# Gate and up products of the last layer as 2x2 blocks in seven products, for two batches at once

**Profiler page.** The page is one execution under the profiler, slowest core; times in us unless marked ns, Lnnn a source line. Parts: engine busy times, 40 slices in busy tenths (PEclk is TensorE's granted clock), DMA queues, the critical chain, the costliest instruction groups (busy, mean ns, idle before and its releaser), DMA issues.

```text
span 1667.0 us, 19087 instructions
## 1 busy us (share of the span) xinstructions
PE 1456.6 (87%) x6123; PEld 926.7 (56%) x6156; DVE 1142.4 (69%) x1722; ACT 968.8 (58%) x1269; POOL 467.9 (28%) x434
## 2 busy tenths in 40 slices
PE   5676579998986799997689999678999999999999
PEld 2222234444442466664544444356788888888887
DVE  6899679999997899995877777976522222222223
ACT  5756499999995799996347787744321121221211
POOL 0000133544430222220044554453231331321211
PEclk9999799999997999998789999989999999999999
DMA  7866642222204998874845454562210110100002
GB/s 283 281 202 209 238 157 67 73 64 70 76 20 122 278 222 209 209 183 145 326 125 179 143 193 138 172 209 81 75 38 1 38 39 1 39 3 36 0 13 89
DMA packets 105493, 210.34 MB, mean 126 GB/s; under 512 B 11508, under 2 KB 28404, under 8 KB 101684
## 3 DMA queue, kind: packets, MB, share of 16 engines
q1 hardware_dynamic: 90500, 173.72, 30.5%
q0 software_dynamic: 14896, 35.40, 9.7%
HBM read 140.13 MB, written 52.17 MB: 115 GB/s over the span
## 4 chain that ended last, share of the span: by engine, by line
PE 46%; DVE 3%; DMA 2%; issue 1%; POOL 1%; ACT 1%; SPq 0%; DVEq 0%; POOLq 0%; ACTq 0%
PE ffn_po L2553 11%; PE ffn_pg L2533 10%; PE ffn_pu L2533 10%; PE moe_psum L1940 8%; PE moe_psum L1961 4%; PE moe_psum L1928 1%; PE moe_psum L1879 1%; PE moe_psum L1951 0%; DMA rows_of_z<-moe_zrow 0%; PE ffn_pg L1680 0%; PE ffn_pu L1680 0%; DVE up_front L1615 0%; DMA in_part<-expert_out,moe_source 0%; DVE up_front L1652 0%; PE ffn_po L1622 0%
## 5 line engine op out<-in xcount | busy, mean ns | idle before, releaser
L2618 DVE SCALAR_TENSOR_TENSOR up_front<-ffn_pu,ffn_up_scale,up_front 128x512 f32<-128x512 f32 x64 | 47.9, 750 | 279.2 <-PE ffn_pu L2533 271.8
L2462 ACT ACTIVATE up_front<-ffn_pg,ffn_gate_chunk 128x512 f32<-128x512 f32 x64 | 43.7, 688 | 313.3 <-PE ffn_pg L2533 313.3
L2506 POOL TENSOR_TENSOR ffn_hl<-up_front,ffn_hh 128x512 fp32r<-128x512 f32 x64 | 83.1, 1301 | 373.9 <-ACT ffn_hh L2469 373.9
L2628 DVE SCALAR_TENSOR_TENSOR x<-ffn_po,ffn_out_scale,x 128x512 f32<-128x512 f32 x128 | 95.5, 750 | 74.5 <-PE ffn_po L2553 74.5
L2553 PE MATMUL ffn_po<-ffn_hh,ffn_wh 128*128 128x512 f32 x256 | 101.7, 397 | 6.3 <-POOL ffn_hl L2506 6.3
L2533 PE MATMUL ffn_pg<-zhi,ffn_wh 128*128 128x512 f32 x256 | 102.6, 401 | 0.0
L2553 PE MATMUL ffn_po<-ffn_hh,ffn_wl 128*128 128x512 f32 x256 | 101.1, 395 | 0.0
L2533 PE MATMUL ffn_pu<-zhi,ffn_wh 128*128 128x512 f32 x256 | 101.0, 395 | 0.0
L2553 PE MATMUL ffn_po<-ffn_hl,ffn_wh 128*128 128x512 f32 x256 | 100.6, 393 | 0.0
L2533 PE MATMUL ffn_pg<-zhi,ffn_wl 128*128 128x512 f32 x256 | 100.4, 392 | 0.0
L2533 PE MATMUL ffn_pu<-zhi,ffn_wl 128*128 128x512 f32 x256 | 100.4, 392 | 0.0
(11 more groups left out here) (355 smaller groups left out, 3952.7 us busy)
## 6 DMA issues: line engine op xcount, KB each, us to landing
wkv_k<-in_fside SPq DMA_DIRECT2D x64, 256.0 KB, 4.4
ratio<-wkv_fn SPq DMA_DIRECT2D x64, 256.0 KB, 3.0
wkv_ek<-exp_k SPq DMA_DIRECT2D x48, 256.0 KB, 3.2
wkv_ekv<-exp_k_times_v SPq DMA_DIRECT2D x48, 256.0 KB, 4.1
expert_out<-moe_eo SPq DMA_DIRECT2D x39, 256.0 KB
up_front<-in_gated SPq DMA_DIRECT2D x8, 1024.0 KB, 5.0
x<-in_x SPq DMA_DIRECT2D x4, 1024.0 KB, 7.1
down_first_a<-in_down_raw SPq DMA_DIRECT2D x16, 256.0 KB, 2.8
```

The lines of the kernel that those rows point to most:

```text
L2462: eng.activation(hf[t], p_g[t][:, :], ACT.Silu, scale=scale).then_inc(*E(f"silu{t}").inc)
L2506: eng.tensor_tensor(hl[t][slot % 2][:, :], hf[t], hh[t][slot % 2][:, :].bitcast(F32), ALU.subtract).then_inc(*E(f"hl{t}").inc)
L2618: eng.scalar_tensor_tensor(hf[t], p_u[t][:, :], scale, hf[t], ALU.mult, ALU.mult).then_inc(*E(f"h{t}").inc)
L2628: eng.scalar_tensor_tensor(x[:, o, :], p_o[:, o, :], out_s[:, o:o + 1], x[:, o, :], ALU.mult, ALU.add).then_inc(*E("x").inc)
```

**Old kernel.**

| | before |
|---|---|
| time, runs | 1668.80, 1675.23 and 3835.56 us, median 1675.23 |
| span of the profiled execution | 1667.0 us |
| PE busy | 1456.6 us (87%) |
| DVE busy | 1142.4 us (69%) |
| ACT busy | 968.8 us (58%) |
| POOL busy | 467.9 us (28%) |

**Reference program.**

```python
xh = fwht(z * SU_ug)                       # 512 channels, Hadamard transform
gate, up = xh @ W_gate.T, xh @ W_up.T      # 512 -> 2048 each, times Wscale_ug
h = silu(gate) * up * SU_dp                # 2048
y = h @ W_down_transformed.T               # 2048 -> 512, times Wscale_dp
x = x + y                                  # residual
```

**Change tried.** For two batches at once, gate and up of one tile of 128 hidden units are a 2x2 block matrix (gate and up by the halves of the channels, A) times a 2x2 block matrix (halves of the channels by two batches, B). The change forms the result from seven block products instead of eight (Winograd's form of Strassen's scheme). Four of the seven weight blocks are sums or differences, S1 to S4, made on GpSimd (`mix`); four of the blocks of the input are sums, T1 to T4, made once for a pair of batches; five additions per tile on VectorE and one copy on ScalarE (`seed`) put the results together. One product is 6 matmuls of the same shape as before, so a tile for two batches takes 42 instead of 48.

The loop now runs over 2 pairs of batches x 8 chunks, 16 steps; in the first (n = 0) the eight products stay as they were, with 96 matmuls. The weights are loaded and split once for each pair, that is twice in all; gate and up of a tile have one buffer for their high and one for their low parts, of seven blocks of 256 columns. The input of the second pair is made at n = 3 to 6, among the products of the first. The raw copy of the transformed input is kept (`z_raw`) for the sums. The down products keep their number and shape.

```diff
-WCOLS = 2 * GU + DN
+BLOCK = 2 * P
+S2, A11, S1, S4, S3, A12, A22 = range(7)
+A21 = S1
+B11, B21, B22, T3, T2, T1, T4 = range(7)
+B12 = 7
+SUMS_AS_MADE = (T1, T2, T3, T4)
...
 UP_AHEAD = CT * EXPERTS // 8
...
+    N = 2 * NCHUNK
+    SWAPPED = (NCHUNK - 1, N - 1)
...
+    def z_raw(self, eng, i, m):
+        if i < 2:
+            eng.wait_ge(*self.E("z_low").at(CT * i + m))
+        eng.wait_ge(*self.E("turned").at(CT * i + m))
+        eng.activation(self.transformed(i, AS_MADE[m]), self.bank_turned(CT * i + m), ACT.Copy).then_inc(*self.E("zraw").inc)
...
+    def sum_of(self, eng, q, kind):
+
+        a, b, op = {T1: (B12, B11, ALU.subtract), T2: (B22, T1, ALU.subtract), T3: (B22, B12, ALU.subtract), T4: (B21, T2, ALU.subtract)}[kind]
...
+            def high(n, t):
+                eng.wait_ge(*start.raw_in[t].at(2 * n + 1))
+                if n == 1:
+                    eng.wait_ge(*plain_done(1, t, "up"))
+                elif n >= 2:
+                    eng.wait_ge(*part_done("p4", of(n - 1, t)))
+                if n:
+                    eng.wait_ge(*E("mix").at(8 * (n - 1) + 4 * t + 3))
+                for at in pieces(n):
+                    eng.activation(wh[t][:, at], start.raw[t][:, at], ACT.Copy).then_inc(*w_hi[t].inc)
...
+            def low(n, t):
+                for piece, at in enumerate(pieces(n)):
+                    eng.wait_ge(*w_hi[t].at(2 * n + piece))
+                    mid = at.start + 2 * BLOCK
+                    sooner, rest = slice(at.start, mid), slice(mid, at.stop)
+                    eng.tensor_tensor(wl[t][:, sooner], start.raw[t][:, sooner], wh[t][:, sooner].bitcast(F32), ALU.subtract)
+                    eng.tensor_tensor(wl[t][:, rest], start.raw[t][:, rest], wh[t][:, rest].bitcast(F32), ALU.subtract).then_inc(*w_lo[t].inc)
+
+            def mix(n, t):
+                slot = lambda k: start.raw[t][:, k * BLOCK:(k + 1) * BLOCK]
+                eng.wait_ge(*start.raw_in[t].at(2 * n + 1))
+                eng.tensor_tensor(slot(S3), slot(A11), slot(A21), ALU.subtract).then_inc(*E("mix").inc)
+                eng.tensor_tensor(slot(S1), slot(A21), slot(A22), ALU.add).then_inc(*E("mix").inc)
+                eng.wait_ge(*E("mix").at(8 * (n - 1) + 4 * t + 1))
+                eng.tensor_tensor(slot(S2), slot(S1), slot(A11), ALU.subtract).then_inc(*E("mix").inc)
+                eng.wait_ge(*E("mix").at(8 * (n - 1) + 4 * t + 2))
+                eng.tensor_tensor(slot(S4), slot(A12), slot(S2), ALU.subtract).then_inc(*E("mix").inc)
...
+            for n in range(2, N):
+                if n == NCHUNK:
...
+                else:
+                    low_h(n - 1, 1, 1)
+                    low_h(n - 1, 0, 1)
+                    low(n, 1)
+                if n == SWAPPED[0]:
...
+                    low(n + 1, 0)
+                    for kind in ON_POOL:
+                        inp.low_of_on_pool(eng, kind)
+                    mix(n + 1, 1)
+                    low(n + 1, 1)
+                    low_h(n, 0, 0)
...
+                else:
+                    low(n + 1, 0)
...
+                    mix(n + 1, 1)
+                    low_h(n, 0, 0)
+                    low_h(n, 1, 0)
+                    if n + 2 < N:
+                        mix(n + 2, 0)
+                    low_down(n)
...
+            def product(bank, t, w, z, first=True):
+
+                n = 0
+                for k in range(2):
+                    rows = slice(w * BLOCK + k * P, w * BLOCK + (k + 1) * P)
+                    cols = slice(k * TIME, (k + 1) * TIME)
+                    for part, of_z in ((wh, zh), (wh, zl), (wl, zh)):
+                        done = eng.matmul(bank, part[t][:, rows], of_z[:, z, cols], start=first and n == 0, stop=n == 5, skip_group_check=not first)
+                        n += 1
+                return done
...
+            def group(n, t):
+
+                g = of(n, t)
...
+                eng.wait_ge(*w_lo[t].at(2 * n))
+                if g == 0:
+                    eng.wait_ge(*inp.E("zraw").at(2 * CT - 1))
+                    eng.wait_ge(*inp.E("z_low").at(2 * CT - 1))
+                else:
+                    eng.wait_ge(*sum_done("u4", g - 1))
+                renewed(T2)
+                product(near, t, S2, T2).then_inc(*E("part").inc)
+                if g:
+                    eng.wait_ge(*silu_done((g - 1) // 2 + 1, 0, (g - 1) % 2))
+                renewed(B11)
+                product(banks[1], t, A11, B11).then_inc(*E("part").inc)
+                if g:
+                    eng.wait_ge(*sum_done("c12", g - 1))
+                renewed(T1)
+                product(far, t, S1, T1).then_inc(*E("part").inc)
+                eng.wait_ge(*w_lo[t].at(2 * n + 1))
+                if g:
+                    eng.wait_ge(*sum_done("c21", g - 1))
+                renewed(T3)
+                product(banks[3], t, S3, T3).then_inc(*E("part").inc)
+                eng.wait_ge(*E("seed").at(g))
+                renewed(B22)
+                product(near, t, S4, B22).then_inc(*E("part").inc)
+                renewed(B21)
+                eng.wait_ge(*sum_done("u2", g))
+                product(banks[1], t, A12, B21, first=False).then_inc(*E("part").inc)
+                eng.wait_ge(*sum_done("c22", g))
+                renewed(T4)
+                product(banks[3], t, A22, T4, first=False).then_inc(*E("part").inc)
...
+                group(1, b)
+            for n in range(2, N):
+                group(n, 0)
+                if n in SWAPPED:
+                    group(n, 1)
+                for b in range(2):
+                    for o in range(CT):
+                        down(n - 1, b, o)
+                        if n == 3 and b == 1:
...
+                if n not in SWAPPED:
+                    group(n, 1)
+            for b in range(2):
+                for o in range(CT):
+                    down(N - 1, b, o)
...
+            def hidden(n, b, t):
+                eng.wait_ge(*sum_done("c22" if b else "c21", of(n, t)))
+                eng.wait_ge(*silu_done(n, b, t))
+                up, gate = (hf[1][t], u4) if b else (u2, hf[0][t])
+                eng.scalar_tensor_tensor(hf[b][t], up, up_s[:, n % NCHUNK, t:t + 1], gate, ALU.mult, ALU.mult).then_inc(*E(f"h{b}").inc)
...
+            def second_sum(n, t):
+                g = of(n, t)
+                eng.wait_ge(*part_done("p1", g))
+                eng.wait_ge(*E("seed").at(g))
+                eng.tensor_tensor(u2, banks[1], u2, ALU.add).then_inc(*E("sum").inc)
+
+            def fourth_sum(n, t):
+                g = of(n, t)
+                eng.wait_ge(*sum_done("u2", g))
+                eng.wait_ge(*part_done("p5", g))
+                eng.tensor_tensor(u4, banks[2 - first_bank(g)], u2, ALU.add).then_inc(*E("sum").inc)
...
+            for n in range(1, N):
...
+                    second_sum(n, t)
+                    fourth_sum(n, t)
+                    later_up(n, t)
+                    later_gate(n, t)
+                    if n in (3, 5):
...
+                    hidden(n, 1, t)
+                    sooner_up(n, t)
+                    hidden(n, 0, t)
...
+                        inp.z(eng, CT * i + 3)
+                    if (t == 1) == (n in SWAPPED):
+                        for b in range(1 if n == 1 else 0, 2):
+                            for o in range(CT):
```

More of the change, by code:

```diff
@@ L1531, in __init__ @@
     def __init__(self, core, scope, d, up_front):
[L1532 to L1535, removed]
+        self.d, flat = d, up_front[:, :, :].rearrange("p k n -> p (k n)")
+        self.raw, self.raw_down = [flat[:, t * RAW:(t + 1) * RAW] for t in range(HT)], flat[:, HT * RAW:HT * RAW + DN]
+        at = HT * RAW + DN
+        self.y, at = flat[:, at:at + CT * CH], at + CT * CH
+        self.u2, self.u4, self.h = (flat[:, at + k * TIME:at + (k + 1) * TIME] for k in range(3))
         sb = lambda n, shape, dt=F32: core.sb(scope, n, shape, dt)
@@ L1567, in __init__, with parts @@
         self.su, self.spare = start.su_ug, start.spare
[L1568 to L1571, removed]
         self.gathered = core.queue_event("in3_gathered", 2 * TPB)
+    def parts(self, core, scope):
+        self.zh = core.sb(scope, "zhi3", [P, 7, 2 * TIME], F32R)
+        self.zl = core.sb(scope, "zlo3", [P, 7, 2 * TIME], F32R)
+        (b11, b21), (b12, b22) = ((g[:, 0:2 * TIME], g[:, 2 * TIME:]) for g in self.g)
+        (t1, t2), (t3, t4) = ((y[:, 0:2 * TIME], y[:, 2 * TIME:]) for y in self.y)
+        self.whole = {B11: b11, B21: b21, B22: b22, B12: b12, T1: t1, T2: t2, T3: t3, T4: t4}
@@ L1590, in load_ratio @@
[L1590 to L1597, removed]
+        if i == 1:
+            eng.wait_ge(*self.gathered[TPB - 1].at(1))
+        elif i >= 2:
+            eng.wait_ge(*self.E("cols_of_y").at(CT * i + CT - 1))
@@ L1675, in turn @@
[L1675 to L1681, removed]
+        even, odd = (self.tile(i, 2 * pair + k) for k in range(2))
+        apart = self.tile(i, 1) if pair else self.spare
@@ L1859, in _ @@
```

(283 more changed lines are left out.)

545 lines of the change are left out of this document (331 added, 214 removed).

**Predicted.** Layer 3 was taken as bound by TensorE: 41 us for 180 fewer matmuls and a 6.3 us wait saved, less about 3 us at the start and 3 to 6 us at the second pair, gave 1633 us, 8 in 10 between 1622 and 1652.

**Effect.** The edit saved 0.53% of the run time.

The kernel took 1663.14 us after the change, against 1670.84 us before (medians of 20 runs each); the ratio is 0.9947, 95% interval 0.9933 to 0.9962. That is faster by half a per cent, 8 to 9 us, where 1633 us were forecast.

The account below looks back on a forecast made before the run.

Parts of the forecast that it names:

- The listed terms: Layer 3: 41 us from matmuls and a 6.3 us wait saved, about 3 us and 3 to 6 us lost.
- the rest must stay hidden: Layer 3 steps: GpSimd's and VectorE's other work fits behind TensorE's 132 matmuls, 30 us a step.
- The matmuls: Gate and up in layer 3: 1356 matmuls instead of 1536, 180 fewer at 0.228 us, saving 41 us.
- VectorE has 22 operations of about 0.75 us: VectorE in a step of two tiles and eight down products: 16.5 us of work, which fits in 30 us.
- Some 20 us of 30: GpSimd in one step: splits and sums 15 us, plus four low halves of h at 1.3 us; it fits.
- 3 to 6 us: Where the second pair of batches begins and its seven input parts are renewed: a loss of 3 to 6 us.
- the wait of 6.3 us for the low half of h: Before one early down product: should go, since a whole group of products now stands between.
- 0.228 us each: TensorE's steady part in layer 3: distance between neighbouring matmuls, from 438 in 100 us; it prices the matmuls removed.
- The start: Start of layer 3: extra copies on ScalarE delay the second batch's input, a loss of about 3 us.

**Why the prediction was wrong.**

The forecast was 1633 us, faster by over 2%; measured were 1663.14 us against 1670.84, a ratio of 0.9947. The 180 matmuls did go, but some 30 us of the 41 us that they were worth came back, most of it as waits and as a wider distance between the matmuls that are left. The forecast was reckoned from 1675.23 us, the median of three runs of the kernel before; over 20 runs it is 1670.84 us. The listed terms give 1634 to 1637 us from the first and 1630 to 1633 us from the second, so the base does not explain the miss.

**The main cause, against "the rest must stay hidden".** GpSimd's new work made TensorE wait. From the first to the last matmul of layer 3 TensorE waited 26.4 us after the change and 8.8 us before. With the weight sums on GpSimd cut to 8 of 256 columns, and VectorE's work untouched, the kernel took 1644.18 us, 19 us less than the changed kernel, and the waits fell to 11.5 us. Two ways in which that work delays TensorE follow below; how the 19 us divide between them is not shown beyond the 7 us measured for one of them.

**The matmuls: right.** 180 fewer at 0.228 us apart were to give 41 us. With an eighth product put back in every group the time from the first to the last matmul grew by 29.9 us, while the waits in it shrank by 11.1 us: 41.0 us for 180 matmuls.

**"VectorE has 22 operations of about 0.75 us": wrong where GpSimd is busiest.** VectorE's busy time came out as summed in the second pair of batches (53 us of 100, 16.3 us of a step of 30.7). But the price was read from operations with one operand in PSUM. The change puts the sums into SBUF, so that the multiplication that makes h reads two operands from there, and then it took longer while GpSimd worked: a mean of 1.28 us over its largest group of 30 (0.75 us undisturbed), 6.86 us once. The adds behind it came late, and a down product waited 5.4 us. With one operand of these multiplications moved back to PSUM, and all of GpSimd's work kept, they took 0.74 us and the kernel 1656.05 us, 7 us less. The Trainium skill says so, on its page SBUF — State Buffer, section "Who interferes with whom": a VectorE instruction with two SBUF inputs contends with a GpSimd instruction that reads SBUF, one with at most one SBUF input, outside the two-port modes, does not. The trace agrees: the 150 sums with a PSUM operand all took 0.68 to 0.70 us.

**"Some 20 us of 30" on GpSimd, so it stays hidden: wrong in the conclusion.** The price was somewhat low (77 us of 100 in the second pair, 23.6 us of a step of 30.7), and past the first step of the second pair TensorE indeed never waited. But a busy share under one says nothing of order and of what else is needed in the same step: in the first pair, with the gathers and the second pair's sums on top, GpSimd ran at 83 to 88%, and its queue came late. Where the second pair begins, TensorE waited 6.2 us for a sum on VectorE and, through it, for a low part of h that stood behind four weight sums; with these four put after it, the wait was 3.3 us (the layer as a whole was not shorter in that one run). All waits around that place came to 11.8 us, where 3 to 6 us were forecast.

**The clock: left out of the sum, and it made no difference.** During the two longest waits, 5.4 and 6.2 us, the granted clock fell to 0.50 of full speed, the lower of the two levels, 1.2 GHz, and some 14 matmuls ran at it, about 0.43 us apart instead of 0.23: close to 3 us. But before the change it fell just so during the wait of 6.3 us for the low half of h, and there too some 14 matmuls ran at 0.50.

**"0.228 us each", the distance between matmuls: wrong for those that are left, 0.2324 us instead of 0.2290 (means of the last 900 matmuls).** Over 2124 matmuls (1356 for gate and up, 768 for down) that is 7.2 us. With 192 unused bytes ahead of the parts of the input, and nothing else changed, they stood 0.2289 us apart. Cause: the addresses of the operands in SBUF; which property of them counts was not tried.

Together: 17.6 us of waits and 7.2 us of distance are 25 us of the 30 us between the 41 us of the matmuls and the 11.3 us by which the stretch from the first to the last matmul in fact shrank. The other 5 us are small differences added up from the traces: at full clock 44 distances between matmuls were over 0.26 us without a listed wait, against 7 before, many of them beside a wait or a transpose, which is 6 us more; the distances that hold a wait were 2 us longer on top of it; and the transposes and transforms of the input took 3 us less. With the weight sums cut to 8 columns and the 192 bytes together the kernel took 1640.37 us, and that stretch was 35.7 us shorter than before the change.

**The start: right.** About 3 us were set against it; the second batch's input was ready 2.3 us later. The wait of 6.3 us for the low half of h in front of the first down product went, but for 0.9 us.

**What to carry to other kernels.**

Fewer matmuls pay in full only while everything that replaces them stays out of TensorE's way: count what moves to GpSimd, and then look where VectorE's operands lie, since here an operation that took two of them from SBUF kept its undisturbed 0.75 us only while GpSimd left it alone. Keep one operand in PSUM where it comes from there anyway. In an engine that works in order, put what others wait for ahead of what is due later, even if the engine is not full. And look in the kernel before for a cost found in the one after: the lower clock behind a long wait stood in both.

**What the runs showed that was not expected.**

A VectorE operation that waits for GpSimd was not always let in between two GpSimd instructions: at 1180.97 us it waited until the fifth of them had ended, and in the kernel with the multiplications read from PSUM two operations of 0.75 us took 9.74 us across eight. Cutting GpSimd's work into pieces of 512 columns (1.3 us each) did not bound the wait by one piece. In these long waits the split ahead of which it was at last let in had 256 columns. Elsewhere it was let in at the next boundary, ahead of 512 columns too; what decides stays open.

The addresses of matmul operands in SBUF moved the distance between matmuls of 512 columns by 1.5%, 0.2324 to 0.2289 us, in both kernels that had the 192 bytes; the five without them showed 0.2324 to 0.2333 us in their last 900 matmuls.
